# Moving two GpSimd bias additions behind the norm of the same slot, and narrowing the wait of the score matmuls, in a graph transformer layer

## What was changed

GpSimd's add_bo and add_b2 stood behind scale_prob and rstd2 in each slot; they now stand behind ln1_apply, ahead of scale_prob, and treat a pair one slot later than they did (`before` in place of g, g - 2 in place of `before`). The two additions that the prologue thereby no longer has to make are left out there. scores(g) in the pipeline wait until d_probT is at g - 2 and no longer at g: each of the three copies and the block transpose adds 2, the block transpose comes last, and so the wait is for the three copies. For pair 3, whose four groups all leave by copies, the first copy counts nothing and the last one 4, so that the lower value means that all copies are done.

```diff
 (gpsimd, slot)
                     pool.wait_ge(d_hlo, g - 3 * UNIT + 6)
                     ln1_apply(g + 2 * UNIT, par)
+                if has(-1):
+                    add_bo(before, 1 - par)
+                if has(-2):
+                    add_b2(g - 2 * UNIT, par)
                 if has(0):
                     scale_prob(g, 0)
                     scale_prob(g, 1)
                 if has(-1):
                     rstd2(before)
-                if has(0):
-                    add_bo(g, par)
-                if has(-1):
-                    add_b2(before, 1 - par)
                 if has(3):
                     rstd1(g + 3 * UNIT)
 (gpsimd, prologue)
                 ln1_apply(5 * UNIT, 1)
                 rstd2(1 * UNIT)
-                add_bo(3 * UNIT, 1)
                 add_b2(1 * UNIT, 1)
                 scale_prob(3 * UNIT, 0)
                 scale_prob(3 * UNIT, 1)
                 rstd1(6 * UNIT)
-                add_b2(2 * UNIT, 0)
                 rstd2(2 * UNIT)
 (tensor)
-            def scores(g):
+            def scores(g, banks=0):
                 pe.wait_ge(a_qk, g + UNIT)
-                wait(pe, d_probT, g)
+                wait(pe, d_probT, g - banks)
 (tensor, slot)
                 if has(0):
-                    scores(g)
+                    scores(g, QUARTER)
 (vector)
-            def probT_out(g, j, half):
+            def probT_out(g, j, half, inc=QUARTER):
                 dve.wait_ge(s_probT, g + HALF * j + QUARTER * (half + 1))
-                dve.tensor_copy(probT[:, j, 4 * half:4 * half + 4, :],
-                                att[:, 2 * j + half, :].rearrange("p (h q) -> p h q", h=4)).then_inc(d_probT, QUARTER)
+                i = dve.tensor_copy(probT[:, j, 4 * half:4 * half + 4, :],
+                                att[:, 2 * j + half, :].rearrange("p (h q) -> p h q", h=4))
+                if inc:
+                    i.then_inc(d_probT, inc)
 (vector, prologue)
-                probT_out(3 * UNIT, 0, 0)
+                probT_out(3 * UNIT, 0, 0, 0)
...
-                probT_out(3 * UNIT, 1, 1)
+                probT_out(3 * UNIT, 1, 1, HALF)
```

## What the kernel has to compute

```python
nx = _ln(x, ln1_g, ln1_b)
q, k, v = (split_heads(nx @ w + b) for w, b in ((wq, bq), (wk, bk), (wv, bv)))
bias = jnp.where(adj_matrix > 0, 0.1 * edge_attr_matrix * adjf, -jnp.inf)[:, None]
attn = jax.nn.softmax(jnp.einsum('bhqd,bhkd->bhqk', q, k) / np.sqrt(HD) + bias, axis=-1)
out = jnp.einsum('bhqk,bhkd->bhqd', attn, v).transpose(0, 2, 1, 3).reshape(b, s, d)
x1 = residual + (out @ wo + bo)
n2 = _ln(x1, ln2_g, ln2_b)
mlp = jax.nn.gelu(n2 @ w1 + b1, approximate=False) @ w2 + b2
return x1 + mlp
```

## Where the time went without the edit

| | |
|---|---|
| time, median of 3 | 716.76 us |
| profiled execution | 715.95 us, span 714.2 us |
| PE busy | 688.7 us (96%) |
| DVE (VectorE) busy | 606.4 us (85%) |
| ACT (ScalarE) busy | 490.7 us (69%) |
| POOL (GpSimd) busy | 335.8 us (47%) |
| granted TensorE clock | full in all 40 slices of the span |
| chain that ended last | PE 72%, DVE 11%, DMA 6%, issue 4%, SyncE's queue 3%, POOL 2% |

### One profiled run, no edit

The page is one execution under the profiler, slowest core; times in us unless marked ns, Lnnn a source line. Parts: engine busy times, 40 slices in busy tenths (PEclk is TensorE's granted clock), DMA queues, the critical chain, the costliest instruction groups (busy, mean ns, idle before and its releaser), DMA issues.

```text
span 714.2 us, 22213 instructions
## 1 busy us (share of the span) xinstructions
PE 688.7 (96%) x7280; PEld 669.8 (94%) x7280; DVE 606.4 (85%) x2135; ACT 490.7 (69%) x1575; POOL 335.8 (47%) x382
## 2 busy tenths in 40 slices
PE   8999999999999999999999999999999999999998
PEld 7889989989899898999989899898999989999997
DVE  6999988899888988878899787988888988888874
ACT  4886857777576876758777577775768677667731
POOL 2364545434546345545445555345554445544410
PEclk9999999999999999999999999999999999999999
DMA  9112244323344332344323344232443323342100
GB/s 294 40 39 58 56 106 112 93 69 93 75 110 110 82 94 68 86 110 108 86 65 100 81 110 110 71 83 72 105 110 91 87 75 93 83 98 61 42 20 29
DMA packets 165074, 62.07 MB, mean 87 GB/s; under 512 B 119344, under 2 KB 161072, under 8 KB 165040
## 3 DMA queue, kind: packets, MB, share of 16 engines
q1 hardware_dynamic: 163952, 60.59, 33.0%
q10 hardware_dynamic: 1088, 1.05, 0.5%
HBM read 38.81 MB, written 22.81 MB: 86 GB/s over the span
## 4 chain that ended last, share of the span: by engine, by line
PE 72%; DVE 11%; DMA 6%; issue 4%; SPq 3%; POOL 2%; DVEq 0%; ACT 0%; POOLq 0%; ACTq 0%
PE step L171 23%; PE mlp L176 19%; PE mix L176 6%; PE att L176 5%; PE mix L171 5%; PE att L447 4%; PE mix L476 4%; DVE probT L925 3%; PE att L456 3%; DMA sneg<-prob_dram 2%; PE step L492 2%; DMA prob_dram<-prob 2%; SPq L249 1%; SPq L236 1%; DVE probT L920 1%
## 5 line engine op out<-in xcount | busy, mean ns | idle before, releaser
L343 POOL TENSOR_TENSOR prob<-prob,rinv 128x512 f32<-128x512 f32 x128 | 130.6, 1042 | 186.5 <-DVE rinv L916 186.3
L749 ACT ACTIVATE prob<-sneg,mneg 128x128 f32<-128x128 f32 x512 | 198.6, 390 | 5.4 <-DVE mneg L909 2.2
L741 ACT ACTIVATE h<-step,bias_col 128x256 f32<-128x256 f32 x192 | 79.1, 473 | 108.3 <-DVE h_lo L846 74.6
L176 PE MATMUL mlp<-w_lo,h_hi 128*128 128x256 f32 x512 | 146.0, 285 | 0.1
L176 PE MATMUL mlp<-w_hi,h_lo 128*128 128x256 f32 x512 | 143.0, 279 | 0.0
L176 PE MATMUL mlp<-w_hi,h_hi 128*128 128x256 f32 x512 | 142.8, 279 | 0.0
L909 DVE CUSTOM_DVE_ANT_0 sneg<-att,edge_bias 128x128 f32<-128x128 f32 x512 | 114.6, 286 | 0.3 <-issue 0.2
L846 DVE TENSOR_TENSOR h_lo<-h,h_hi 128x512 fp32r<-128x512 f32 x128 | 100.8, 788 | 12.8
L171 PE MATMUL step<-n2T_hi,w_lo 128*128 128x256 f32 x384 | 110.2, 287 | 0.0
L171 PE MATMUL step<-n2T_hi,w_hi 128*128 128x256 f32 x384 | 107.3, 279 | 0.0
L171 PE MATMUL step<-n2T_lo,w_hi 128*128 128x256 f32 x384 | 107.2, 279 | 0.0
(11 more groups left out here) (124 smaller groups left out, 1920.0 us busy)
## 6 DMA issues: line engine op xcount, KB each, us to landing
x_in<-in_x_dram SPq DMA_DIRECT2D x32, 256.0 KB, 2.8
x_res<-in_x_dram SPq DMA_DIRECT2D x32, 256.0 KB, 2.7
out_dram<-y SPq DMA_DIRECT2D x32, 256.0 KB, 2.4
prob_dram<-prob SPq DMA_DIRECT2D x28, 256.0 KB, 2.4
sneg<-prob_dram SPq DMA_DIRECT2D x112, 64.0 KB, 2.7
nx_dram<-nx SPq DMA_DIRECT2D x27, 256.0 KB, 2.2
nx_z<-nx_dram SPq DMA_DIRECT2D x108, 64.0 KB, 2.6
adj_in<-in_adj_dram SPq DMA_DIRECT2D x32, 128.0 KB, 2.4
```

Source lines behind the costliest of these rows:

```text
L176: mm = nc.tensor.matmul(psum, l, r[:, k, :], start=first and t == 0, stop=last and t == 2, skip_group_check=skip)
L343: pool.tensor_tensor(prob[:, j, heads, :], prob[:, j, heads, :], rinv[:, j, heads].unsqueeze(2).to_broadcast([P, 4, P]), ALU.mult).then_in ...
L741: act.activation(h[:, cc % 2, i, :], bank[:, i * T:(i + 1) * T], ACT.Gelu, bias=bias_col[:, 3 * DC + c:3 * DC + c + 1]).then_inc(a_h, 1)
L749: e = act.activation(prob[:, j, hh, :], sneg[:, j, hh, :], ACT.Exp, bias=mneg[:, j, hh:hh + 1], scale=-1.0, accum_out=lsum[:, j, hh:hh + 1])
```

## Forecast, written ahead of the run

The prediction took TensorE to bound the steady part, its one repeated wait there being the scores' for the block transpose. 716.8 - 15.8 removed + 6 given back gave about 707 us, range 701 to 714.5.

## Measured

New time over old: 0.9917, so faster.

The changed kernel takes 710.93 us (median of 4 runs, 710.38 to 711.65) against 716.94 us for the kernel before on the same chip: a ratio of 0.9917, 95% interval 0.990 to 0.9935. It is 6.0 us faster; 707.0 was forecast, with a range of 701 to 714.5. The profiled execution took 710.58 us with a span of 708.8 us, 5.4 us shorter than before; TensorE's granted clock is 1.0 of full in both.

The account below looks back on a forecast made before the run.

Parts of the forecast that it names:

- The term removed: TensorE's score matmuls waiting for VectorE's block transpose into probT: whole wait goes, 1.3 us a pass, 15.8 us.
- The term given back: Additions reaching the last hidden chunk's split delay qT's write; one slot of two waits about 0.5 us, 6 us over 12 passes.
- the traced wait: TensorE's matmuls needing qT's bank: a new wait of about 0.5 us in one slot of two, after 0.28 us slack.
- the second collision: GpSimd's moved additions beside VectorE's split of the last hidden chunk: 0.9 us lost in each slot.
- The other side: Additions beside the last chunk's split cost VectorE 1.4 us in both slots, reaching TensorE whole: about 722 us; slower, chance 0.10.

## Afterwards

### Why the gain was there, and why it was smaller than forecast

**The main cause.** GpSimd's two additions slow the VectorE operation that they run beside, and the change moved this collision from a place that cost TensorE 1.4 us a pass of the two-slot loop to one that cost it 0.8. In the kernel before, the cast and the subtraction that split the first hidden chunk took 0.94 and 1.59 us beside them in one slot of two, 0.42 and 0.69 alone; the copies of the probabilities and the block transpose behind them came late and TensorE's scores waited. In the changed kernel the two additions run beside the split of the last hidden chunk instead. With the additions cut to 8 columns in the old order, the kernel took 699.61 us and every slot 20.86 us. With the additions alone moved, and the wait of the scores left as it was, it took 710.87 us (ratio 0.9920), as with the whole change (0.9917).

**The narrowed wait of the scores.** The prediction credited both parts of the change together with removing the wait. That the moved additions do it was right; the narrowed wait added nothing measurable to them. Alone it gave 1.1 us (ratio 0.9984): the scores still waited 8.6 us in all, now for the copies of the probabilities, which the slow split delays too, and the transpose of n2, two steps behind the scores, waited 5.3 us for the gelu, whose buffer VectorE frees only after the block transpose.

**The term removed.** It was put at 1.3 us a pass, 15.8 us. A pass took 43.13 us, and two undisturbed slots take 2 x 20.86 = 41.72 us, so 1.41 us a pass, 16.9 us over 12 passes, were there to be had. The step held, to about 1 us.

**The term given back, the step that failed in size.** The prediction saw that the additions would run into the split of the last hidden chunk, put the loss at 0.9 us a slot (measured 1.09 in one and 0.91 in the other, from the cast's 1.51 - 0.42 and the subtraction's 1.60 - 0.69), and expected one new wait of about 0.5 us a pass, 6 us in all. There are two new waits in that slot. The v projection writes the first bank of `att` anew and waits for the fourth score maximum behind the split; its first two matmuls start 0.54 and 0.22 us after the one before them where neighbours are 0.12 us apart, 0.52 us lost. Then the softmax, late by the same maximum (ScalarE waited 1.21 us there), brings qT late to the first MLP matmuls, whose gaps are 0.32 and 0.23 us, 0.31 us lost. The slot is 21.69 us long in place of 20.86: 0.52 + 0.31 = 0.83 us a pass, 10.0 us over 12 passes. Only the release of a bank by way of qT was traced ahead, not the one by way of the scores.

The untraced wait is not what made the term too small. The write of qT does not depend on the v projection; it ended 13.10 us after the scores of its slot, where it ended 12.18 us after them before, and the MLP matmuls that need its bank started 0.06 us later. So by these rows, though no run takes the v projection's wait away, the late qT alone would bring the slot to 21.69 us, and the v projection only took 0.52 us of it earlier. What was mis-sized is the price of the traced wait: qT came 0.92 us later, with 0.28 us of slack before, and TensorE lost 0.83 us. The prediction's own 0.9 less 0.28 is 0.6 us, and it went on with 0.5. In the other slot qT came 0.91 us later too, but had ended 1.12 us ahead of the matmuls before: that slack did hold, and the slot took 20.86 us.

**Outside the loop** the prediction had no term. The bo addition of pair 3, which waited for its load in the prologue and kept the b2 addition of pair 1 back to 69.72 us, is gone from there; the b2 addition moved forward to 62.60 us, beside the second norm's application. Timeline of the changed kernel there:

```profile
62.60 1.26 POOL L336 TENSOR_TENSOR x_b<-x,rows_in 128x512 f32<-128x512 f32 x1
...
62.66 1.66 DVE L954 TENSOR_SCALAR n<-x,mv,rs 128x256 f32<-128x256 f32 x2 [0.58 <-POOL rs L326]
...
64.47 0.63 PE L491 MATMUL step<-ident,n 128*128 128x128 f32 x4 [1.87 <-DVE n L954]
```

Before, the norm took 0.73 us for the two and TensorE waited 0.95 us, so 0.9 us more is lost here. The sum is then 16.9 - 10.0 - 0.9 = 6.0 us, against 5.4 us between the spans and 6.0 us between the medians, where the forecast had 15.8 - 6 = 9.8; 1.1 us too little in the term removed made up for a part of the 4.9 us too little in what was given back. Of the rest against the spans 0.25 us lies in two slots of the tail, 20.97 and 21.00 us long, and 0.3 us ahead of all this, as the scores before that norm started at 60.42 us in place of 60.12.

**That the second collision is what was given back** is shown by holding the additions until VectorE had split the last chunk, with all work kept: 704.95 us (ratio 0.9848), 5.9 us less than with the additions only moved, no wait of TensorE for the score maxima or for qT in the loop. The 12 passes took 501.4 us in place of 510.8: 9.4 us came back of the 10.0. The tail outside the loop lost 3.4 us again, as the held additions kept the scaling of the probabilities back there. In the loop they stretched the two edge operations from 0.29 and 0.42 us to 0.90 and 1.51 us in turn, which cost TensorE next to nothing: 21 of the 24 slots took 20.85 to 20.87 us.

**The other side** of the forecast, 722 us by a loss of 1.4 us in each slot that comes through to TensorE whole, did not come: VectorE lost 1.09 and 0.91 us, not 1.4, and only one slot of the two carried it through, as 0.83 us.

### What to carry to other kernels

Work of GpSimd that is off the critical path can still cost VectorE most of its own duration (0.5 to 1.1 us for an addition of 1.3, by how much of it was still to run) where the two meet on SBUF operands, so ask of each such addition which VectorE operation it will run beside, and who waits behind that one. Put it beside operations that read PSUM, or beside ones that nobody waits for soon, and look at the slots outside the loop as well. Here the same two additions cost 16.4, 11.3 or 5.3 us beyond short ones by their place (715.97, 710.87 and 704.95 us against 699.61 us), and of the 5.3 us some 4.7 lie in the prologue and the tail. When sizing what a delayed operation costs, follow every semaphore that it releases, directly and through the next engine, to the first slack on TensorE, and subtract that slack once: two waits in a row on the same late operation are not added up, as the one that ends last sets the price.

### What the runs showed of the hardware

The collision is not an even slowdown. The cast at 409.40 us ended 0.28 us after the addition beside it had ended (409.33 + 1.30 = 410.63, and 409.40 + 1.51 = 410.91), and the subtraction at 430.91 ended 0.56 us after its addition (431.95 and 432.51), so that of their 0.42 and 0.69 us only 0.14 and 0.13 were done before GpSimd's addition ended. The other way round, the addition at 430.46 started 0.08 us after the cast at 430.38: the cast kept its 0.42 us, and the addition took 1.49 us in place of 1.30. The Trainium skill, SBUF — State Buffer, section Who interferes with whom, says of VectorE's two-port modes, which a cast can enter, that whichever of the two engines issues first holds the shared port pair for its whole instruction and that the other one blocks; these rows agree with it to 0.14 us. It also says that a VectorE instruction with two SBUF inputs contends with a GpSimd instruction that reads SBUF, as the subtraction did here.

VectorE operations that read PSUM kept their times beside the same additions: the subtraction of n2T's high part from its bank, at 407.96 us, took 0.68 us with the bo addition at 408.07 to 409.36 beside it, and four score maxima behind it 0.28 to 0.29 us each. The same section says that an instruction with at most one SBUF input outside the two-port modes does not contend; the trace agrees.

Where they were not held up in this way the additions took 1.26 to 1.33 us each, also beside operations that they did not slow, where the norm's operations of the same shape on the same engine took 1.04 us. The forecast had used 1.04 us as a lower bound.
